# Reordered work in the gate, attention and feed-forward blocks that end a four-layer network

### What is the reference?

```python
# _L2_ffn_ref, its last lines
    gate = sigmoid(x @ gate_w + gate_b)
    return layer_norm(x + gate * broadcast, out_gamma, out_beta)

# _L3_xattn_ref: QH, KVH, D = 32, 8, 16; keys and values are the context, 512 tokens x 128
    scores = einsum('bkgsd,bktd->bkgst', qh, kh) / sqrt(D)
    out = einsum('bkgst,bktd->bkgsd', softmax(scores, axis=-1), vh)

# _L3_ffn_ref: bitlinear quantises each row to 8 bits by its largest absolute value, weights to -1, 0, 1
    h = square(relu(bitlinear(hidden_states, w_up)))      # 512 -> 1024
    return bitlinear(h, w_down)                           # 1024 -> 512

...
    x = x + _L2_ffn_ref(_layernorm(x), ...)
    x = x + _L3_xattn_ref(_layernorm(x), ctx_512, ctx_512)
    x = x + _L3_ffn_ref(_layernorm(x), L3_ffn_w_up, L3_ffn_w_down)
```

### What does the change do?

No arithmetic changes; four orders do. In the maxima passes VectorE reduces the PSUM banks before it folds the copies. In the output passes TensorE multiplies a head by its values after the scores of the slot that follows, one head later than before, and ScalarE waits for the reuse of `probs` head by head; the transposed maxima of the next batch go through one whole bank at head 8 instead of two part banks at head 3. In the gate block the keys' split and transposes move to the middle of the slot, ahead of the gate products, and VectorE does the gate sums before the low parts of the queries. In the feed-forward, the norm of the next batch is done at the end of a slot, VectorE quantises rows first in a slot, and TensorE does the four up products of a batch together, ahead of the down products of the batch before.

```diff
 # gate block: TensorE
                 def turn_k(b):
+                    pe.wait_ge(n5T_lo_done, TPB * b + TPB)
                     pe.wait_ge(k_lo_done, b + 1)
...
                     if k < B:
+                        turn_k(k)
                         gates(k)
-                        turn_k(k)
 # gate block: ScalarE
-                    if k < B:
-                        keys_hi(k)
                     if 0 <= k - 2 < B:
                         queries(k - 2)
                     if k < B:
                         norm5(k)
                         n5_hi(k)
+                        keys_hi(k)
                     if 0 <= k - 2 < B:
                         copy_q(k - 2)
                     if k < B:
+                        copy_k(k)
                         sigmoids(k)
-                        copy_k(k)
 # gate block: VectorE
                     if k < B:
-                        keys_lo(k)
                         l2_ffn.shifts(dve, k)
+                    if 0 <= k - 1 < B:
+                        gate_sums(k - 1)
                     if 0 <= k - 2 < B:
                         queries_lo(k - 2)
-                    if 0 <= k - 1 < B:
-                        gate_sums(k - 1)
                     if k < B:
                         n5_lo(k)
+                        keys_lo(k)
 # attention: TensorE
-                def turn_negmax(b, bank_of, col):
+                def turn_negmax(b, bank):
                     pe.wait_ge(negmax_done, 2 * b + 2)
-                    for half in range(2):
-                        for i in range(2):
-                            m = pe.transpose(bank_of(half).bitcast(F16)[0:QH, col + i * P:col + (i + 1) * P],
-                                             negmax[:, 2 * half + i, :, :].rearrange("p e j -> p (e j)"), ident_h[:])
-                        m.then_inc(negmaxT_ready, 1)
+                    for t in range(TPB):
+                        m = pe.transpose(bank.bitcast(F16)[0:QH, t * P:(t + 1) * P],
+                                         negmax[:, t, :, :].rearrange("p e j -> p (e j)"), ident_h[:])
+                    m.then_inc(negmaxT_ready, 1)
...
                     if h % 4 == 0 and h >= 8:
                         pe.wait_ge(weighed_done, KVH * b + h // 4 - 1)
+                    if h == 8 and b + 1 < B:
+                        pe.wait_ge(negmaxT_done, b + 2)
...
                     for j in range(PAIR):
                         for half in range(2):
+                            if 2 * j + half == 9 and b + 1 < B:
+                                pe.wait_ge(weighed_done, KVH * b + 1)
+                                turn_negmax(b + 1, pX[3][:, 0, :])
                             if j + 1 < PAIR:
                                 scores(b, j + 1, half, follows)
-                            weigh(b, 2 * j + half)
-                        if j == 1 and b + 1 < B:
-                            turn_negmax(b + 1, lambda i: pX[3][:, i, :], 2 * SPARE)
+                            if j or half:
+                                weigh(b, 2 * j + half - 1)
+                    weigh(b, QH - 1)
 # attention: ScalarE
                     for j in range(PAIR):
-                        if QH * b + 2 * j >= 4:
-                            act.wait_ge(pv_ready, QH * b + 2 * j - 2)
                         for half in range(2):
                             for odd in range(2):
                                 n = 4 * j + 2 * half + odd
+                                if half == 0 and QH * b + 2 * j >= 4:
+                                    act.wait_ge(pv_ready, QH * b + 2 * j + odd - 3)
                                 act.wait_ge(sT_ready, 2 * QH * b + n + 1)
 # attention: VectorE
+                        dve.wait_ge(s_ready, 4 * n + 4)
+                        dve.tensor_reduce(maxes[:, j, 3, :], pX[3][:], AX.X, ALU.max).then_inc(direct_done, 1)
                         dve.wait_ge(s16_done, 3 * n + 3)
                         dve.tensor_tensor(fold1[:], s[:, :, 0:S // 2], s[:, :, S // 2:S], ALU.max).then_inc(folded, 1)
-                        dve.wait_ge(s_ready, 4 * n + 4)
-                        dve.tensor_reduce(maxes[:, j, 3, :], pX[3][:], AX.X, ALU.max).then_inc(direct_done, 1)
...
-                        if h == 3 and b + 1 < B:
-                            move_negmax_out(b + 1, lambda i: pX[3][:, i, :], 2 * SPARE)
+                        if h == 8 and b + 1 < B:
+                            move_negmax_out(b + 1, pX[3][:, 0, :])
 # feed-forward: TensorE
                     if k < B:
                         turn_rows(k)
-                    for t in range(TPB):
-                        if k < B:
+                        for t in range(TPB):
                             up(k, t)
-                        if 0 <= k - 1 < B:
+                    if 0 <= k - 1 < B:
+                        for t in range(TPB):
                             turn_hidden(k - 1, t)
                             if t >= 1:
                                 down(k - 1, t - 1)
-                    if 0 <= k - 1 < B:
                         down(k - 1, TPB - 1)
 # feed-forward: ScalarE
+                norm7(0)
                 for k in SLOTS:
                     if k < B:
-                        norm7(k)
                         rounded_rows(k)
-                    for t in range(TPB):
-                        if k < B:
+                        for t in range(TPB):
                             relu(k, t)
+                            square(k, t)
+                    for t in range(TPB):
+                        if t == 2 and k + 1 < B:
+                            norm7(k + 1)
                         if 0 <= k - 1 < B:
                             copy_hidden(k - 1, t)
-                        if k < B:
-                            square(k, t)
 # feed-forward: VectorE (norm is statistics and shifts; results takes the tiles first to last)
+                norm(0)
                 for k in SLOTS:
+                    if 0 <= k - 2 < B:
+                        results(k - 2, 0, 2)
                     if k < B:
-                        l3_mid.statistics(dve, lambda t: xres[:, TPB * k + t, :], k, None)
+                        quantised_rows(k)
                     if 0 <= k - 2 < B:
-                        results(k - 2)
-                    if k < B:
-                        l3_mid.shifts(dve, k)
+                        results(k - 2, 2, TPB)
                     if 0 <= k - 1 < B:
                         hidden_scales(k - 1)
-                    if k < B:
-                        quantised_rows(k)
-                    if 0 <= k - 1 < B:
                         quantised_hidden(k - 1)
+                    if k + 1 < B:
+                        norm(k + 1)
```

More of the change, by code:

```diff
@@ L1975, in program @@
             W = DH + 1
-            SPARE = 288
             def rows_of(odd, n):
@@ L1981, in move_negmax @@
             def move_negmax(sp, b):
-                sp.wait_ge(negmaxT_done, 2 * b + 2)
+                sp.wait_ge(negmaxT_done, b + 1)
                 for odd in range(2):
@@ L2025, in maxima @@
                                 if j == 0 and half == 0:
-                                    turn_negmax(b - 1, lambda i: pX[0][:, i, :], 0)
-                                    pe.wait_ge(negmaxT_done, 2 * b)
+                                    turn_negmax(b - 1, pX[0][:, 0, :])
+                                    pe.wait_ge(negmaxT_done, b)
                             elif follows == 2 and half == 0:
@@ L2139, in maxima, with move_negmax_out @@
                     if b == 0:
-                        move_negmax_out(0, lambda i: pX[0][:, i, :], 0)
-                def move_negmax_out(b, bank_of, col):
+                        move_negmax_out(0, pX[0][:, 0, :])
+                def move_negmax_out(b, bank):
                     if b >= 1:
                         dve.wait_ge(negmax_moved[b - 1], 32)
[L2145 to L2148, removed]
+                    dve.wait_ge(negmaxT_ready, b + 1)
+                    dve.tensor_copy(negmaxT[:], bank.bitcast(F16)[0:QH, 0:S]).then_inc(negmaxT_done, 1)
                 def outputs(b):
@@ L2325, in copy_hidden @@
                     act.activation(hqT[:, t, :, :].rearrange("p k s -> p (k s)"), pH[:], ACT.Copy).then_inc(hqT_done, 1)
+                norm7(0)
                 for k in SLOTS:
                     if k < B:
-                        norm7(k)
                         rounded_rows(k)
+                        for t in range(TPB):
+                            relu(k, t)
+                            square(k, t)
                     for t in range(TPB):
-                        if k < B:
-                            relu(k, t)
+                        if t == 2 and k + 1 < B:
+                            norm7(k + 1)
                         if 0 <= k - 1 < B:
                             copy_hidden(k - 1, t)
-                        if k < B:
-                            square(k, t)
             @block.vector
```

(21 more changed lines are left out.)

### What does the profiler show before the change?

The page is one execution under the profiler, slowest core; times in us unless marked ns, Lnnn a source line. Parts: engine busy times, 40 slices in busy tenths (PEclk is TensorE's granted clock), DMA queues, the critical chain, the costliest instruction groups (busy, mean ns, idle before and its releaser), DMA issues. The chain is left out here.

```text
span 2999.1 us, 42027 instructions
## 1 busy us (share of the span) xinstructions
PE 1922.8 (64%) x13980; PEld 917.3 (31%) x13988; DVE 2153.5 (72%) x3562; ACT 1312.9 (44%) x1840; POOL 752.4 (25%) x922
## 2 busy tenths in 40 slices
PE   5328589999999999960043338776245747567746
PEld 2213244444444444420021202134112414234423
DVE  4568589998999989977576631157577878777864
ACT  4112156566565555630002101037666566666554
POOL 0037455655556555532200010000000000000000
PEclk7569799999999999985566669978555555555567
DMA  2110255565553323228400040001210000000001
GB/s 89 42 39 1 64 166 174 161 180 162 165 155 101 84 70 87 71 72 309 163 0 0 0 162 0 0 0 57 112 43 1 6 38 3 1 2 2 2 14 42
DMA packets 152472, 213.16 MB, mean 71 GB/s; under 512 B 34242, under 2 KB 111938, under 8 KB 148128
## 3 DMA queue, kind: packets, MB, share of 16 engines
q1 hardware_dynamic: 96484, 152.34, 15.4%
q0 software_dynamic: 38976, 50.83, 6.0%
q10 hardware_dynamic: 16896, 8.39, 1.0%
HBM read 201.46 MB, written 76.87 MB: 93 GB/s over the span
## 5 line engine op out<-in xcount | busy, mean ns | idle before, releaser
L124 PE MATMUL moeU<-hT_hi,wup_hi 128*128 128x512 f16 x768 | 295.6, 385 | 63.6 <-DVE wdn_lo L681 53.1
L2171 DVE TENSOR_TENSOR probs_lo<-probs 128x2048 f16<-128x2048 f32 x128 | 287.6, 2288 | 61.2 <-ACT probs L2108 61.2
L2108 ACT ACTIVATE probs<-pX 128x1024 f32<-128x1024 f32 x256 | 248.2, 1021 | 142.7 <-PE pX L2054 142.7
L126 PE MATMUL moeU<-hT_hi,wup_lo 128*128 128x512 f16 x768 | 294.9, 384 | 0.0
L984 POOL DMA_INDIRECT hT_lo<-h_rows,gather_at x224 | 241.5, 1078 | 202.4 <-POOL gather_at L981 162.0
L996 POOL DMA_INDIRECT choice_rows<-hT_lo,scatter_at x224 | 240.5, 1074 | 193.6 <-ACT hT_lo L941 131.6
L911 ACT ACTIVATE hT_hi<-moeS 128x512 f16<-128x512 f32 x224 | 133.6, 597 | 337.5 <-PE moeS L869 335.6
L125 PE MATMUL moeU<-hT_hi,wup_hi 128*128 128x512 f16 x672 | 256.9, 382 | 0.0
L760 DVE MAX8 sim_top<-dn_t 128x8 f32<-128x512 f32 x320 | 220.5, 689 | 21.8
L2098 ACT ACTIVATE s<-pX 128x1024 f16<-128x1024 f32 x192 | 183.1, 1021 | 117.2 <-PE pX L2034 117.2
L124 PE MATMUL pX<-values_hi,probs 128*128 128x17 f16 x2048 | 179.0, 177 | 82.9 <-DVE probs_lo L2171 82.9
(11 more groups left out here) (386 smaller groups left out, 4361.6 us busy)
## 6 DMA issues: line engine op xcount, KB each, us to landing
choice<-choice_rows SPq DMA_DIRECT2D x16, 1536.0 KB, 8.5
wup_f<-in_L_ffn_wg_dram SPq DMA_DIRECT2D x56, 384.0 KB
wup_f<-in_L_ffn_wu_dram SPq DMA_DIRECT2D x56, 384.0 KB
wdn_f<-in_L_ffn_wd_dram SPq DMA_DIRECT2D x56, 256.0 KB
wdn_f<-in_L_ffn_wd_dram SPq DMA_DIRECT2D x112, 128.0 KB
factor<-in_L_ffn_factors_dram ACTq DMA_DIRECT2D x32, 256.0 KB, 8.8
d_w<-in_L_ffn_d_w_dram SPq DMA_DIRECT2D x2, 4096.0 KB
qT_spill<-qT_stage SPq DMA_DIRECT2D x3, 2048.0 KB, 6.3
```

The source lines that it names most:

```text
L124: pe.matmul(out, lhs_hi, rhs_hi, start=first, stop=False)
L126: return pe.matmul(out, lhs_lo, rhs_hi, start=False, stop=last)
L2108: act.activation(probs[(2 * j + odd) % 4][:, 2 * half:2 * half + 2, :], pX[n % 3][:], ACT.Exp, scale=DH ** -0.5).then_inc(exp_done, 1)
L2171: dve.tensor_tensor(probs_lo[h % 3][:], probs[h % 4][:], probs_top[h % 4], ALU.subtract)\
```

### How long did it take before?

| | us |
|---|---|
| median of 3 runs (range) | 3010.87 (3010.76 to 3013.91) |
| the profiled execution | 3000.99, span 2999.1 |
| VectorE busy | 2153.5 (72%) |
| TensorE busy | 1922.8 (64%) |
| ScalarE busy | 1312.9 (44%) |
| granted TensorE clock in the attention passes | 0.50 to 0.53 of full speed |

### Did it help?

New time over old: 0.9587, so faster.

The kernel takes 2888.48 us (2885.24 to 2890.25) against 3010.82 us: 0.9587 of the time before, 95% interval 0.9574 to 0.9600, so 122.3 us less.

What follows compares the result with a forecast made beforehand. The prediction took rings of waits between TensorE, ScalarE and VectorE, not the busiest engine, to set each stage's period. Its terms, 48 + 50 + 13 + 26 = 137 us, gave 2874 us, within 2838 to 2920.

Steps and rivals of the forecast that it cites:

- Maxima, predicted 48 us: Maxima passes: with the reduction first the fold leaves the ring; head pair 4.34 to 3.54 us, about 48 us less.
- Output passes, predicted 50 us: Output passes: value products one head later let VectorE bind; two pairs 11.85 to 10.14 us, 50 us counted.
- Gate block, predicted 13 us: Gate block: sums before queries hide VectorE's 6.22 us wait, and less in earlier slots; an estimated 13 us.
- Feed-forward, predicted 26 us: Feed-forward: quantising first and the norm early cut a slot from 34.7 to 26 us; 26 us over three slots.
- its way to a slower end: Output passes: lagged products hold probability buffers, stalling ScalarE and VectorE 2.5 us more per pair; 3084 us; chance slower 0.02.

### Why was the prediction right, and where a term was mis-sized?

The prediction was 2874 us, a gain of 137 us; the kernel takes 2888.48 us, a gain of 122.3. The main cause of the gain is the attention, 109.2 us by the traces (688.66 to 579.45 us): two rings of waits were opened, and VectorE, idle for part of each ring before, now works almost without a break (78.17 of 80 us in an output pass). That the total lies within 15 us of the forecast is in part luck: the attention gave 11 us more than its two terms (98 us), the feed-forward 21 us less than its own.

1. *Maxima, predicted 48 us.* The step said that the fold of the copies lies in a ring (reduction from PSUM, next products into that bank, third copy, fold, reduction) and that with the reduction first VectorE's own work becomes the period, 3.54 us a head pair in place of 4.34. The period is 3.57 us, and with this order alone put back the kernel took 2941.66 us, 53.2 more, of which the traces give 51.4 to the attention and 2 to its start. Right; the allowance for the first pairs of a pass was not needed.

2. *Output passes, predicted 50 us.* The step said that multiplying a head by its values one head later (the lag) takes the newest low part out of the ring, so that VectorE binds at 10.14 us for two pairs. The period is 9.96 us, and without the lag the kernel took 2939.62 us, the attention 56.9 us longer. The end state was right, and the size a little low. The step was incomplete in its reason: the lag alone does not do it. The change also lets ScalarE wait for its buffers head by head and not pair by pair (the finer waits). With the lag kept and that wait put back to one for a pair, the kernel took 2933.68 us and the attention 46.5 us more, because lagged products release the buffers later and the first exponentials of a pair then wait 1.80 us for them. The finer waits without the lag gave almost nothing either (the period was 11.84 us). Each edit opens one ring and leaves the other; only both give the whole. The prediction named late buffers as its way to a slower end and did not see that the diff's finer waits are the answer to just that.

3. *Gate block, predicted 13 us.* The step said that VectorE waits 6.22 us for the queries ahead of sums that were ready, and that doing the sums first hides that wait and a little more in earlier slots. With the old order put back the block took 9.65 us more by the trace and the kernel 6.9 us more. The mechanism was right for the end of the block: the sums of the last batch no longer stand behind queries that VectorE waits 5.9 us for. The sums start 12.1 us earlier, counted from the first norm, and the low parts of the queries, now behind them, take back 2.4. In the four earlier slots nothing was won: from the first norm to the end of the last gates the changed order takes 123.4 us and the old one, put back, 123.0. ScalarE's timeline of the changed kernel shows a wait that the step did not count:

```profile
2103.57 3.77 ACT L1845 ACTIVATE kT_stage<-gateT 128x1024 f16<-128x1024 f16 x4 [9.30 <-DMA kT_spill<-kT_stage]
2107.20 2.10 ACT L1837 ACTIVATE gate<-gateG 128x512 f32<-128x512 f32 x4
```

The copies of the keys now stand ahead of the sigmoids, and the last of them wait 9.30 us for the store of the keys of the batch before. Those keys were copied by 2065.66, but SyncE issues their store only at 2094.68, behind a store of queries (2094.30). The last gate products end at 2105.0, so without the wait the last sigmoid could end at about 2105.6, and not at 2109.3: an estimate of 3.7 us from this trace, which no run tried. With the old order the copies stand behind the sigmoids and do not wait.

4. *Feed-forward, predicted 26 us.* This term failed: the block gave 5.0 us between the two traces, and with its old order alone put back it took 5.7 us more. The step was that a slot goes from 34.7 to 26 us, 8.7 less in three slots, with about nothing at the end. First, only two slots were 34.7 us long; the one between the first two roundings, which has no older batch to carry, lasted 24.8 us before and 25.1 after. The first two roundings before (ScalarE's timeline); the next two start at 2917.30 and 2951.98:

```profile
2857.63 2.56 ACT L2301 ACTIVATE q<-n,minus_magic 128x512 bf16<-128x512 f32 x4 [6.14 <-DVE n L2360]
...
2882.43 2.56 ACT L2301 ACTIVATE q<-n,minus_magic 128x512 bf16<-128x512 f32 x4 [6.21 <-issue]
```

Second, a slot became 29.4 and 30.4 us, not 26. Followed through the changed kernel by its timeline (ScalarE and VectorE), the ring is the rounding, the up products, the relus and squares of four tiles, two copies of the older batch's hidden rows, the next norm, two results, and the quantising:

```profile
2803.19 2.56 ACT L2301 ACTIVATE q<-n,minus_magic 128x512 bf16<-128x512 f32 x4 [4.07 <-DVE n L2361]
...
2810.96 1.11 ACT L2314 ACTIVATE hidden<-ffnU,deq 128x1024 f32<-128x1024 f32 x1 [2.00 <-PE ffnU L2251]
...
2822.46 2.92 ACT L2292 ACTIVATE n<-xres,l_mid_shift,l_mid_rstd 128x512 f32<-128x512 f32 x4
...
2826.81 0.75 DVE L2390 SCALAR_TENSOR_TENSOR xres<-ffnY,hdeq,xres 128x512 f32<-128x512 f32 x1 [1.47 <-PE ffnY L2270]
2827.47 2.28 DVE L2354 TENSOR_REDUCE amax<-n 128x4 f32<-128x2048 f32 x1
```

The next quantising starts at 2827.47, 24.3 us after the rounding, because the norm stands behind the copies on ScalarE (it ends at 2825.38) and the two results stand behind down products that TensorE now begins only after all up products (the second ends at 2827.56, and is the last that the quantising waits for); quantising takes another 6.1 us. The mean granted clock of TensorE over the block was 0.77 after and 0.72 before, and 0.72 with the old order put back, so a part of what the slots did gain may be the clock's; no run separates the two. Third, the end of the block grew by 4.5 us (44.65 us from the last rounding to the last result before, 49.18 after): the hidden maxima of the last batch, ready at 2849.99, started at 2861.99, behind results that waited for those late down products. The last result before (the last rounding starts at 2951.98):

```profile
2995.88 0.75 DVE L2389 SCALAR_TENSOR_TENSOR xres<-ffnY,hdeq,xres 128x512 f32<-128x512 f32 x1 [0.97 <-PE ffnY L2269]
```

and, after (the last rounding starts at 2833.56), the end of the hidden rows on ScalarE, the reductions and the last result on VectorE:

```profile
2848.93 1.06 ACT L2318 ACTIVATE hidden<-hidden 128x1024 f32<-128x1024 f32 x1
...
2861.99 4.59 DVE L2366 TENSOR_REDUCE hmax<-hidden 128x1 f32<-128x1024 f32 x4
...
2881.99 0.75 DVE L2390 SCALAR_TENSOR_TENSOR xres<-ffnY,hdeq,xres 128x512 f32<-128x512 f32 x1 [0.98 <-PE ffnY L2270]
```

With the four reductions moved ahead of the results that stretch shrank by 4.1 us to 45.1. So 26 - 8.7 (a slot too many) - 7.8 (two slots 3.9 us longer than thought) - 4.5 (the end) leaves 5.0.

The Trainium skill's page "TensorE: Matmul & The Clock Gate", section "Architectural detail: the array is 16× 32×32, not 1× 128×128", says that the queues of ScalarE and VectorE are strictly first in, first out. The trace agrees: those four reductions lay ready for 12.0 us (2849.99 to 2861.99) behind results that could not start yet.

### What carries over to other kernels?

Find the ring, not the busy engine: where an engine has the same idle time in each period, follow the waits once around and ask which link could be taken out by order alone. A lag between producer and consumer delays the release of buffers by as much as it loosens the data, so the waits for those buffers must be as fine as the lag; here, of 58 us in the output passes, the lag without finer waits gave 11 and finer waits without the lag about 1. Where a copy into a staging buffer moves ahead in an engine's order, look when the store that frees the buffer is issued. Count the slots of a pipeline in which both stages are present before multiplying, and add what the last slots pay when later work is put first.

### What did the runs show of the hardware?

The stage ahead of the gate block, four recurrent steps that no edit touches, ran at one of two mean granted clocks in 1850 to 1900 us: 0.93 in two of the eight traces, 0.82 or 0.83 in six. The columns are those of the busy times shown for the passes, and the mean granted clock is the third figure from the end, as a share of full speed. Before:

```profile
1850.00:1900.00 50.00, 40.92 (x104) 9.57 (x102) 9.23 (x17) 5.05 (x7) 0.53 (x1) 0.93 0.00 0
```

After:

```profile
1850.00:1900.00 50.00, 41.48 (x97) 9.41 (x96) 8.15 (x16) 4.42 (x6) 0.53 (x1) 0.82 0.00 0
```

A step took 41.0 us in the one and 44.3 us in the other, so about 13 us over the stage, and it isn't the change: the kernel without the lag had 0.93 and 41.0 us as well. A mean between the levels 1.2 and 2.4 GHz says that the clock changed within the stretch; what decides between the two means was not tried. In the attention the clock stayed at the lower level, a mean of 0.50 from 2150 to 2844 us before and from 2156 to 2735 us after, also in the output passes, where TensorE was busy for 73.33 of 80 us.
